# Projection weights of C and z: loads in natural order into buffers of their own, interleaved by the split

## The edit

The weights of C and z are loaded with three DMAs in natural order, into `c_raw` and `z_raw`. These lie where `zst` (for C), and `hT_hi1`, `hT_lo1` and others used later (for z) lie. The split reads them with interleaved access patterns, and two waits protect the shared memory. POOL's subtractions for z stand one block earlier. The twelve loads of small vectors go from ScalarE's queue at the start to SP's, behind the first half of C.

```diff
+        with nc.sbuf_tensor("z_raw", [P, KD, DI], F32) as z_raw:
+            pass
         hT_hi = [keep["hT0"][0], sb("hT_hi1", [P, KD, GR], F32R)]
...
+        with nc.sbuf_tensor("c_raw", [P, KD, DI], F32) as c_raw:
+            pass
         zst = [sb(f"zst{i}", [P, UPG, 4, P]) for i in range(2)]
...
-        def heads_raw(at, src):
-            for a in range(2):
-                for b in range(2):
-                    for k in range(KD):
-                        cols = slice(at + a * DI // 2, at + (a + 1) * DI // 2)
-                        yield a, (w_raw[:, k, cols].rearrange("p (j b n) -> p j b n", j=HPG, b=2)[:, :, b, :],
-                                  wr[:, k, src + (2 * a + b) * HPG * DST:src + (2 * a + b + 1) * HPG * DST]
-                                  .rearrange("p (j n) -> p j n", j=HPG))
+        def by_pair(t, kk, a):
+            return t[:, kk, a * DI // 2:(a + 1) * DI // 2].rearrange("p (b j n) -> p j b n", b=2, j=HPG)
+        def pairs(t, kk, at):
+            return t[:, kk, at:at + DI // 2].rearrange("p (j b n) -> p j b n", j=HPG, b=2)
+        def small_vectors(eng):
...
         (SP)
-            for a, (dst, src) in heads_raw(W_C, c0):
-                eng.dma_start(dst, src).then_inc(s[f"wc{a}_dma"], 16)
-            for a, (dst, src) in heads_raw(W_Z, 0):
-                eng.dma_start(dst, src).then_inc(s["wz_dma"], 16)
+            for a in range(2):
+                if a:
+                    small_vectors(eng)
+                cols = slice(a * DI // 2, (a + 1) * DI // 2)
+                eng.dma_start(c_raw[:, :, cols], wr[:, :, c0 + a * DI // 2:c0 + (a + 1) * DI // 2]).then_inc(s[f"wc{a}_dma"], 16)
+            eng.dma_start(z_raw[:, :, :], wr[:, :, 0:DI]).then_inc(s["wz_dma"], 16)
...
         (POOL, split_z)
-                eng.tensor_tensor(w_lo[:, k, cols], w_raw[:, k, cols], w_hi[:, k, cols].bitcast(F32),
+                eng.tensor_tensor(pairs(w_lo, k, at), by_pair(z_raw, k, a), pairs(w_hi, k, at).bitcast(F32),
                                   ALU.subtract).then_inc(s["wz_lo"], 1)
...
-                    if g == 0 and 4 <= n <= 7:
+                    if g == 0 and 3 <= n <= 6:
                         for j in range(2):
-                            split_z((n - 4) // 2, 2 * (n - 4) % KD + j)
+                            split_z((n - 3) // 2, 2 * (n - 3) % KD + j)
...
         (ACT)
-                for dst, src in loads:
-                    eng.dma_start(dst, src).then_inc(s["v_dma"], 16)
...
+                if g == 1 and k == 0:
+                    eng.wait_ge(s["wz_lo"], 2 * KD)
...
-                split(i % KD, W_C + i // KD * 512, W_C + (i // KD + 1) * 512)
+                kk, q = i % KD, i // KD
+                eng.activation(pairs(w_hi, kk, W_C + q * 512), by_pair((c_raw, z_raw)[q // 2], kk, q % 2), ACT.Copy)\
+                   .then_inc(s["w_hi"], 1)
...
         (DVE)
+                if m == 0:
+                    eng.wait_ge(s["wx_lo"], 3 * KD)
...
-                split(KD + k + 1, k, W_C, W_C + 512)
+                split_c(KD + k + 1, k, 0)
...
-                        split(2 * KD + n, n - 1, W_C + 512, W_C + 1024)
+                        split_c(2 * KD + n, n - 1, 1)
```

More of the change, by code:

```diff
@@ L163, in xin_ready @@
             return (s[f"xin_dma{u}"], 16) if g == 0 else (xin_next[g % 2], 16 * (1 + g // 2))
-        def heads_raw(at, src):
-            for a in range(2):
-                for b in range(2):
-                    for k in range(KD):
-                        cols = slice(at + a * DI // 2, at + (a + 1) * DI // 2)
-                        yield a, (w_raw[:, k, cols].rearrange("p (j b n) -> p j b n", j=HPG, b=2)[:, :, b, :],
-                                  wr[:, k, src + (2 * a + b) * HPG * DST:src + (2 * a + b + 1) * HPG * DST]
-                                  .rearrange("p (j n) -> p j n", j=HPG))
+        def by_pair(t, kk, a):
[3 more added lines that the diff above has]
+        def small_vectors(eng):
+            cw, cb = ins["L0_attn_conv_w"], ins["L0_attn_conv_b"]
+            nb = 2 * DXB // P
+            with nc.allow_non_contiguous_dma("small vectors"):
+                loads = [(a_neg[:, :], ins["L0_attn_A_log"].partition_broadcast(P)),
+                         (dt_bias[:, :], ins["L0_attn_dt_bias"].partition_broadcast(P)),
+                         (conv_w[:, 0:nb, :], cw[0:2 * DXB, :].rearrange("(k p) t -> p k t", p=P)),
+                         (conv_b[:, 0:nb], cb[0:2 * DXB].rearrange("(k p) -> p k", p=P))]
+                for a in range(2):
+                    for b in range(2):
+                        half, at, src = slice(b * HD, (b + 1) * HD), nb + HPG * a, 2 * DXB + (2 * a + b) * HPG * DST
+                        loads += [(conv_w[half, at:at + HPG, :],
+                                   cw[src:src + HPG * DST, :].rearrange("(j n) t -> n j t", j=HPG)),
+                                  (conv_b[half, at:at + HPG],
+                                   cb[src:src + HPG * DST].rearrange("(j n) -> n j", j=HPG))]
+                for dst, src in loads:
+                    eng.dma_start(dst, src).then_inc(s["v_dma"], 16)
         @block.sync
@@ L294, in split_z @@
             def split_z(a, k):
-                cols = slice(W_Z + a * 512, W_Z + (a + 1) * 512)
+                at = W_Z + a * 512
                 eng.wait_ge(s["w_hi"], KD + 2 * KD + a * KD + k + 1)
-                eng.tensor_tensor(w_lo[:, k, cols], w_raw[:, k, cols], w_hi[:, k, cols].bitcast(F32),
+                eng.tensor_tensor(pairs(w_lo, k, at), by_pair(z_raw, k, a), pairs(w_hi, k, at).bitcast(F32),
                                   ALU.subtract).then_inc(s["wz_lo"], 1)
@@ L410, in split_heads @@
                 if i == 0:
-                    eng.wait_ge(s["wc0_dma"], 16 * 2 * KD)
+                    eng.wait_ge(s["wc0_dma"], 16)
                 if i == KD:
-                    eng.wait_ge(s["wc1_dma"], 16 * 2 * KD)
+                    eng.wait_ge(s["wc1_dma"], 16)
                 if i == 2 * KD:
-                    eng.wait_ge(s["wz_dma"], 16 * 4 * KD)
-                split(i % KD, W_C + i // KD * 512, W_C + (i // KD + 1) * 512)
+                    eng.wait_ge(s["wz_dma"], 16)
+                kk, q = i % KD, i // KD
+                eng.activation(pairs(w_hi, kk, W_C + q * 512), by_pair((c_raw, z_raw)[q // 2], kk, q % 2), ACT.Copy)\
+                   .then_inc(s["w_hi"], 1)
             for i in range(KD):
@@ L564, in gate_z, with split_c @@
                                          .rearrange("p (c n) -> p c n", c=UPG), ALU.add, ALU.mult).then_inc(s["z_done"], 1)
+            def split_c(n, k, a):
+                at = W_C + a * 512
+                eng.wait_ge(s["w_hi"], n)
+                eng.tensor_tensor(pairs(w_lo, k, at), by_pair(c_raw, k, a), pairs(w_hi, k, at).bitcast(F32), ALU.subtract)\
+                   .then_inc(s["wx_lo"], 1)
             rows_in(0)
```

## The program it belongs to

```python
x + _L0_attn_ref(_layernorm(x), ...)       # the mixer's own norm stands inside
h = rmsnorm(hidden_states, ln1_w)
zxbcdt = x @ in_proj_w                     # 512 x 2576
z, xb, Bc, Cc, dt = split(zxbcdt, [D_INNER, D_INNER + D_XB, ...])      # 1024, 256, 256, 1024, 16
xBC = silu(causal_depthwise_conv(concat([xb, Bc, Cc]), conv_w, conv_b))   # 4 taps
...
y = rmsnorm(y * silu(z), norm_w)           # 16 heads of 64
```

## Where the time went without the edit

| | |
|---|---|
| median of 3 runs | 1455.87 us |
| the profiled execution: own time, span | 1456.05 us, 1453.9 us |
| PE, PEld | 1385.4 us (95%), 1110.3 us |
| DVE | 960.9 us (66%) |
| ACT | 641.2 us (44%) |
| POOL | 488.0 us (34%) |
| DMA packets in all, and under 512 B | 84360, 27695 |
| DMA packets from 0 to 45 us, and under 512 B | 23106, 21568 |
| DMA rate, 17 to 30 us; 30 to 50 us | 217 GB/s; 82 GB/s |
| PE busy, 30 to 50 us | 15.83 us |
| DVE busy, 30 to 50 us | 17.23 us |

### Its profile

The page is one execution under the profiler, slowest core; times in us unless marked ns, Lnnn a source line. Parts: engine busy times, 40 slices in busy tenths (PEclk is TensorE's granted clock), DMA queues, the critical chain, the costliest instruction groups (busy, mean ns, idle before and its releaser), DMA issues.

```text
span 1453.9 us, 20837 instructions
## 1 busy us (share of the span) xinstructions
PE 1385.4 (95%) x7268; PEld 1110.3 (76%) x7268; DVE 960.9 (66%) x1322; ACT 641.2 (44%) x1123; POOL 488.0 (34%) x479
## 2 busy tenths in 40 slices
PE   6899999989999997999999999999998789999997
PEld 4677777756666665888888888888886689999996
DVE  6879697789999996233333333233346879999996
ACT  4444454555555554221111121121212258888885
POOL 2612121247777675111010111010101336556652
PEclk9999999999999999999999999999999879999999
DMA  9133122833222222410000001020037724444433
GB/s 203 60 114 106 70 88 77 245 112 119 102 102 102 103 103 83 156 30 15 30 29 14 29 14 32 26 83 26 0 114 245 271 53 72 76 80 71 74 53 44
DMA packets 84360, 124.47 MB, mean 86 GB/s; under 512 B 27695, under 2 KB 44079, under 8 KB 84272
## 3 DMA queue, kind: packets, MB, share of 16 engines
q1 hardware_dynamic: 71488, 103.62, 21.8%
q0 software_dynamic: 8736, 18.62, 7.7%
q10 hardware_dynamic: 4048, 1.10, 0.3%
HBM read 81.37 MB, written 43.78 MB: 86 GB/s over the span
## 4 chain that ended last, share of the span: by engine, by line
PE 55%; DVE 2%; issue 1%; DMA 1%; ACT 1%; ACTq 0%; POOL 0%; DVEq 0%; POOLq 0%
PE fin_bank L1951 52%; PE fin_bank L2087 1%; DMA out_dram<-result_rows,put_idx 1%; PE fin_bank L2106 1%; PE fin_bank L2019 0%; PE fin_bank L2007 0%; PE fin_bank L2075 0%; DVE ff_w_lo L1736 0%; DVE onehot L1844 0%; ACT gu_hi L1632 0%; DVE fi_bn L1771 0%; DVE gu_lo L1863 0%; ACT ff_w_hi L1610 0%; ACTq L1337 0%; POOL out_dram L1564 0%
## 5 line engine op out<-in xcount | busy, mean ns | idle before, releaser
L1698 DVE TENSOR_TENSOR ff_prod<-ff_prod,fin_bank 128x512 f32<-128x512 f32 x64 | 44.0, 688 | 263.2 <-PE fin_bank L1951 263.2
L1951 PE MATMUL fin_bank<-ff_hT_hi,ff_w_hi 128*128 128x512 f32 x512 | 202.7, 396 | 3.2 <-DVE ff_w_lo L1706 3.2
L1951 PE MATMUL fin_bank<-ff_hT_lo,ff_w_hi 128*128 128x512 f32 x512 | 202.5, 395 | 0.0
L1951 PE MATMUL fin_bank<-ff_hT_hi,ff_w_lo 128*128 128x512 f32 x512 | 202.5, 395 | 0.0
L1450 POOL TENSOR_TENSOR ff_w_lo<-ff_stage,ff_w_hi 128x1024 fp32r<-128x1024 f32 (+1 forms) x24 | 56.5, 2356 | 410.6 <-ACT ff_w_hi L1600 406.2
L544 DVE SCALAR_TENSOR_TENSOR conv_acc<-raw,conv_w,conv_acc 128x512 f32<-128x512 f32 x144 | 115.7, 804 | 41.8 <-ACT raw L350 35.6
L649 PE MATMUL pj_bank<-hT_hi,w_in_hi 128*128 128x512 f32 x336 | 135.8, 404 | 6.9 <-POOL w_in_lo L297 4.2
L1585 ACT ACTIVATE ff_prod<-fin_bank 128x512 f32<-128x512 f32 x64 | 38.3, 598 | 231.2 <-PE fin_bank L1951 231.2
L649 PE MATMUL pj_bank<-hT_lo,w_in_hi 128*128 128x512 f32 x336 | 133.6, 398 | 0.0
L649 PE MATMUL pj_bank<-hT_hi,w_in_lo 128*128 128x512 f32 x336 | 132.7, 395 | 0.0
L1863 DVE TENSOR_TENSOR gu_lo<-wx,gu_hi 128x1408 fp32r<-128x1408 f32 (+1 forms) x79 | 124.9, 1620 | 1.6 <-ACT gu_hi L1632 1.6
(11 more groups left out here) (320 smaller groups left out, 3198.3 us busy)
## 6 DMA issues: line engine op xcount, KB each, us to landing
cv_rows<-cst SPq DMA_DIRECT2D x12, 1024.0 KB, 4.3
cv<-cv_rows SPq DMA_DIRECT2D x16, 768.0 KB, 4.2
zs_rows<-zst SPq DMA_DIRECT2D x8, 1024.0 KB, 6.5
zs<-zs_rows SPq DMA_DIRECT2D x16, 512.0 KB, 5.2
wx<-in_L_ffn_Wg_dram SPq DMA_DIRECT2D x8, 704.0 KB, 8.3
wx<-in_L_ffn_Wu_dram SPq DMA_DIRECT2D x8, 704.0 KB, 8.4
w_raw<-in_L_attn_in_proj_w_dram SPq DMA_DIRECT2D x32, 128.0 KB, 3.5
x<-_attn_hidden_states_dram SPq DMA_DIRECT2D x16, 256.0 KB, 5.4
```

What stands on the lines that cost most here:

```text
L1698: eng.tensor_tensor(prod[c][:, :], prod[c][:, :], up_ps[c][:, :], ALU.mult).then_inc(s["prod"], 1)
L1951: mm = eng.matmul(ps, w[a], x[b], start=first and i == 0, stop=last and i == 2)
```

## Measured

The kernel needs nearly the same time, 0.23% less.

The changed kernel takes 1452.6 us (median of 17 runs, 1451.58 to 1455.18) against 1455.9 us before (17 runs). The ratio is 0.9977, with an interval of 0.9970 to 0.9984. That is 3.3 us less, with 2.3 to 4.4 us inside the interval. The profiled execution took 1451.58 us, its span is 1449.8 us.

A forecast was written before the change was run, and what follows sets the result against it. In the first 92 us it took PE to be held by POOL's z subtractions and VectorE's z gate, VectorE otherwise full. Sum: 2.2 + 0.5 - 1 = about 1.7 us less, so 1454.2 us, range 1450.8 to 1457.0.

The forecast's parts named there:

- The start: Start of the kernel: taking the twelve small loads off ScalarE's queue frees the rows' first loads, estimated 0.5 us gained.
- VectorE's idle time: First group of rows, before the first z gate: VectorE gains just its 2.18 us of idleness, counted as 2.2 us.
- PE's 4.2 us wait for POOL: First z product: PE waits until POOL has subtracted the first half of the z weights; the 4.2 us mostly vanish.
- z's late landing: z weights land at 34.85 us, ScalarE standing 2.90 us; with long runs, before ScalarE asks at about 32 us.
- Slow taps beside POOL: VectorE's taps, 4.17 us for three while POOL splits, stay slowed: POOL does the same subtractions, only sooner.
- The longer wait and the slow product: At the z gate PE waits some 8 us; a slow product gives back up to 1.9 us, about 1 reaching the end.
- The small loads' new place, on SP's queue: Small loads issued from about 7 to 16 us; if landing after 20 us, copies of conv blocks start later.
- The prediction's way to a slower kernel: Last small load lands at 22.5 us or later, VectorE's chain starts 2 us late; with slow product 1457.5 us; slower 0.09.
- The other two terms: In the forecast sum: 2.2 us gained from VectorE's idleness, and about 1 us lost to the slow product.

## Looking back

### Why the prediction was right in direction and too small

**The main cause of the measured 3.3 us** (1455.9 to 1452.6 us, ratio 0.9977) is that the twelve loads of small vectors no longer run on ScalarE's queue beside the first loads of x and the weights. Three runs show it. With the small loads put back there, and everything else as changed, the kernel took 1454.93 us, ratio 0.9995 (0.9986 to 1.0005), and most of the gain was gone. With them left out of the kernel before, and nothing else changed, the ratio was 0.9974 (0.9964 to 0.9985). With them left out of the changed kernel it was 0.9974 (0.9964 to 0.9983) too, so little or nothing is left to gain there. (In the two without the small loads constants took the vectors' place, so their full times carry a small doubt from other routing; what is read within the first 92 us carries none.)

The long runs of the weight loads, with POOL's subtractions a block earlier, bring little by themselves. Without the small loads, short and long runs have the same ratio. With the small loads on ScalarE's queue, the long runs show no gain clear of the noise on average, but six of eleven executions (1453.6 to 1454.93 us) lay below all 27 of the kernel before (lowest 1454.97), and five above 1456.9. One of these five was profiled: its first z gate (VectorE's gating of the first z block, for which PE waits) came 1.22 us earlier than in the kernel before, and two products at the slow clock behind it took that back. A small part came with the long runs in every execution. The time of an execution is longer than its span by 2.10 us in the kernel before and by 1.74 us in the changed one; it is 2.10 to 2.12 us in the runs with short-run weight loads and 1.73 to 1.74 us in all with long ones. These 0.36 us of the 3.3 lie outside the span, and why was not shown.

Above all the long runs let SP carry the small loads. With the small loads moved to SP alone, and the weights still in 32 short-run loads, the kernel took 1459.85 us, 3.6 us more than the kernel before beside it, since SP took 8 us to issue C's first half, the small vectors landed at 22.6 us and z at 38.2 us.

**The start: predicted 0.5 us, measured 2.15 us.** This is the step that failed, a term mis-sized by a factor of four. The prediction saw that the small loads hold back the first x rows, but put 0.5 us on it with no row to size it by. The 2.15 us are VectorE's first taps (the first multiply-adds of the convolution) at 23.21 instead of 25.36 us; two other runs with the same loads at the start had them at 23.36 and 23.71 us, so the term is 1.65 to 2.15 us. With the small loads left out of the kernel before, the first taps came 2.71 us earlier. The small loads move only 0.05 MB, but in many pieces: 3520 packets in the first 24 us of the kernel before, on ScalarE's queue, the second line (queue, packets, MB, share of 16 engines):

```profile
q1 hardware_dynamic: 11570, 4.47, 92.1%
q10 hardware_dynamic: 3520, 0.05, 9.4%
```

While the x rows were on their way, from 3 to 6 us, the DMA engines moved data at half the rate (kernel before, then changed kernel; the last number is GB/s):

```profile
3.00:6.00 3.00, 0.00 (x0) 0.00 (x0) 0.00 (x0) 0.00 (x0) 0.44 (x2) 1.00 0.68 137
3.00:6.00 3.00, 0.00 (x0) 0.00 (x0) 1.23 (x3) 0.47 (x2) 0.43 (x2) 1.00 0.92 272
```

With the small loads put back it was 147 GB/s, and with them left out of the kernel before 292 GB/s. The median landing of an x tile fell from 5.4 to 3.6 us with the change, and SP's issues of the first two weight loads from 0.72 and 0.78 us to 0.51 us each. The recorded time of the small packets does not account for the size: up to 6 us it is 1.5% of the engines' time, and up to 10 us 11.1%, or 1.1 us, half of the 2.1 us by which VectorE took up the fourth x tile late. What holds the x rows back beyond that is open. It is not ScalarE's time for issuing the loads: it was done with them at 10.6 us, and in the kernel before it then waited for PE all the same:

```profile
14.09 1.48 ACT L337 ACTIVATE hT_hi<-pj_bank,ln 128x512 fp32r<-128x512 f32 x2 [1.98 <-PE pj_bank L633]
```

The Trainium skill, DMA: Bandwidth & Descriptors, "Queues, rings and completion order", says that each DMA engine takes turns between the queues it has work for, a packet at a time. The traces agree in that the two queues delay each other: x was late beside the small loads, and the small loads took 8.9 us to land, instead of 6.5, beside the long-run weights.

**VectorE's idle time: predicted 2.2 us gained up to the gate, measured 2.12 us** (4.27 us at the gate less 2.15 at the start). The prediction held that PE's 4.2 us wait for POOL would vanish and that of z's earlier landing only VectorE's 2.18 us of idleness would be gained, since VectorE's chain sets the first z gate. That was right: ScalarE split z at 29.68 us without waiting, POOL had finished the first half of z at 38.4 us (predicted 41), and the wait for POOL was gone. With POOL's second half of z moved behind the gate, this came at 51.76 instead of 55.18 us. With POOL a block later PE waited 1.4 us for it and the gate moved by 0.73 us only, though the kernel took 1454.29 us, 1.7 us more, by slow products behind. But the prediction put z's late landing down to the short runs alone. It was the small loads too: without them z was there at 31.0 us in the same short runs, against 34.85.

**Slow taps beside POOL: predicted to stay, and they did.** One tap took 1.79 us beside a subtraction of POOL and 0.75 us alone. The Trainium skill, SBUF — State Buffer, "SBUF: two separate sides", says that an operation of VectorE with two inputs from SBUF and one of GpSimd that reads SBUF lock each other out for the whole instruction. The durations agree: 1.79 us is about the 1.75 us that one of POOL's subtractions took beside it.

**The longer wait and the slow product: predicted 8 us and a loss of about 1 us, measured 5.7 us and 0.98 us.** The product behind PE's wait took 4.52 us at a granted clock of 0.65, against 3.08 us for the same product before. At its end 1.44 us of the gain was lost (4.27 us at the gate, 2.83 at ScalarE's reading of the product, 63.24 against 60.41); 0.47 us came back one gate later, where the kernel before had waited another 0.2 us. The loss of 0.98 us is that up to ScalarE's copy of the second group's dt product (89.25 us, before 92.54), which closes the stretch.

**The small loads' new place, on SP's queue: predicted harmless if they land by 20 us.** They landed at 18.58 us, VectorE waited 0.53 us for them, and leaving them out moved the first taps by 0.04 us. The prediction's way to a slower kernel, their landing at 22.5 us or later, did occur in other runs: 22.6 us where they were moved to SP without the long runs, and nearly, 22.2 us, where they were put back on ScalarE's queue beside the long runs.

The predicted 1.7 us less were 1.6 us short, all of it the term of the start. The other two terms came within 0.1 us of what one pair of traces showed. Since one product at the slow clock makes 1.5 us of difference between executions of like kernels, that closeness is partly luck. A change within 0.2% had been given the chance 0.63; the measured 0.23% lies just beyond, with 0.2% inside its interval (0.16 to 0.30%).

### What to carry to other kernels

Do not judge small strided loads by their bytes, and look at who else uses the DMA engines then: 50 KB in 3520 packets cost this kernel 2.7 us of start and 3.85 us of z's landing. Before moving them behind other loads, count what SP must issue ahead of them; here it issued 1 MB with long runs in 0.51 us, and the same 1 MB in eight loads with 256-byte runs in 7.98 us. When a wait on PE goes away, look for the engine that was busy throughout it, and expect the remaining wait to grow. Reckon with a slow product behind it: here it cost 1.4 us. And when one profile of each kernel is compared, check the clock of every product before a difference is put down to the change.

### What the runs showed of the hardware

The low clock can move rather than go, and the length of PE's last wait did not settle whether it came. In the run with POOL's second half of z moved behind the first z gate a wait of 1.8 us left the product behind it at full clock (3.1 us, 1.00), yet the product behind the following wait, of 2.0 us, took 4.7 us at 0.64. The kernel before and the same kernel without the small loads both waited 1.78 us before the product behind the first z gate: it took 3.08 us in the one and 4.65 us in the other. With the small loads put back, and in two other runs, a wait of 1.85 to 1.86 us between 79 and 84 us was followed by a slow product, here with the row of the former:

```profile
84.30:89.30 5.00, 5.00 (x17) 4.05 (x18) 1.09 (x2) 0.01 (x1) 0.00 (x0) 0.66 0.00 0
```

In the changed kernel's profiled execution the same wait of 1.86 us was followed by the product at full clock:

```profile
80.20:83.70 3.50, 3.46 (x17) 2.94 (x18) 1.15 (x2) 0.01 (x1) 0.00 (x0) 1.00 0.00 0
```

The difference is 1.5 us, as much as a part of this change is worth. It may be why the changed kernel's times spread over 3.6 us (1451.58 to 1455.18); that was not tested, and the readings of a single profile should be taken with it in mind.

From 15 to 20 us the DMA engines moved 217 GB/s with 256-byte runs of weights and the small loads, 220 GB/s with the small loads left out, and 358 GB/s with long runs and the small loads put back. The Trainium skill, DMA: Bandwidth & Descriptors, "Why small descriptors are slow (HBM only)", names a fixed overhead per packet; the direction agrees. Yet with the small loads left out, the kernels with short and with long runs had the same ratio, 0.9974.
